# Expert tiles of 256 places with the second layer's weight halves in one product, norms applied by ScalarE, and zero rows stored at the end of a slot's transfers

## The chip, the cores and the metric

One core of a Trainium2 chip runs the whole program. The metric is the device time of one execution in microseconds (us).

## What is computed

Two layers on x (32 sequences of 100 places, 256 wide), each with cross attention to a context of 1444 places and a feed-forward part; every part adds its result to x after a norm over the 256 channels:

```
x = x + L0_xattn(layernorm(x), ctx)       # 16 heads of 16, softmax over 1444
x = x + L0_ffn(layernorm(x))              # gated, 688 wide, weights from a table of 16 values
x = x + L1_xattn(layernorm(x), ctx)       # linear maps with inputs and weights rounded to 8 bits
x = x + L1_ffn(layernorm(x))              # 12 experts, 640 wide, each place takes its best 3
# an expert: relu(x @ w1[e] + b1[e]) @ w2[e] + b2[e], times a mean gate w_e
```

All 3200 places go through 3 experts each, 9600 pairs of place and expert.

## The kernel before, in words

**Number format.** fp32 values are split into a bf16 part and the bf16 rest, and a product is made of three bf16 products (high by high, high by low, low by high; `TERMS`).

**Attention passes.** Both attention layers and the first feed-forward part run as 32 passes, one per sequence, software-pipelined by hand. A pass has two slots of 48 steps g: slot A (`slot_a(b)`) does the layer 0 attention of sequence b as its main work and prepares layer 1 of sequence b-1 at its side; slot B does the layer 1 attention of b-1 as main work and prepares layer 0 of b+1. In each step PE makes scores (`scores`, line 671), the products with the values (`values`, lines 690 and 692), a piece of K or V for the side job (`chunk`, lines 711 and 716, addresses fixed), and score rows whose maximum DVE takes (`maxima`, line 738; DVE's reduction, line 1354). ACT takes the exponentials, POOL their bf16 rest (line 1203). The order on every engine is written out by step numbers in the tables `PE_A`, `DVE_B`, `POOL_AT` and the like. The side job's maxima begin at step 17 of a slot and need all 18 pieces of its `khat`. The scores of steps 0 and 24 need the row maxima, which DVE writes to `m_parts` (line 1376) and SP's queue moves into three partitions of `qhat` (`load_max`, line 506).

**SP's queue.** Nearly all transfers are issued from SP, in one order: in slot A the `qhat` loads of the side job (lines 482, 484), the context, 18 `khat` loads (line 498), the zero rows (`zero_rows`, line 513: 345 rows of 1 KB from three partitions into `xd_dram`, the buffer in which the expert stage later finds its places), `x_res` (533), the store of x3 (536), and `m_parts` twice; in slot B the next `qhat` loads, `x_q` (548), the store of the split context (`c_dram`, 464), `khat` and so on.

**Norms.** DVE takes mean and variance, POOL raises the variance to -1/2 (`power`, line 1207), and DVE applies both over 100x256 (`norm_apply`, line 1420), three times a pass: `x_q` at step 3 of slot A, x1 at step 14 and x2 at step 32 of slot B.

**Expert stage.** After the passes the kernel sorts the pairs by expert into tiles of 128 places, each tile of one expert; with every expert's last tile filled up there are at most `CT` = 86. Each of the 3 x 25 scatters of POOL (line 1269) writes 128 rows into `xd_dram`. Then for every tile t: SP loads it (line 621), PE transposes it (930), makes the first layer in five chunks of 128 hidden channels, six products each (941), ACT adds the bias and cuts at zero (1168), POOL makes the bf16 rest (1274), and PE makes the second layer: one bias product (950) and 15 products of 256 columns (955), after the next tile's first layer. DVE evacuates (1720) and SP stores. The weights of all experts lie in SBUF; the expert's number is in a register, loaded for four tiles at a time, and a product whose operand depends on it has an operation of PE's sequencer ahead of it. At last POOL gathers the results of each place (line 1280), DVE adds them up, and the output leaves.

Of the kernel before, what the change touches and what calls it, by code (L numbers as in the profile page):

```python
# [26 lines left out]
F32 = mybir.dt.float32  # L27
# [46 lines left out]
ACT_A = {'q0T': 7, 'q0N': 10, 'o1T': 13}  # L74
ACT_B = {'oT': 9, 'y1T': 15, 'ffn0': 21, 'ffn1': 23, 'ffn2': 26, 'q1T': 37, 'q1N': 44}
# [101 lines left out]
def program(nc, a, out, ctx, sem, sems):  # L177
# [6 lines left out]
    yd_dram = nc.dram_tensor("yd_dram", (CT * 128, D), F32, kind="Internal").ap()  # L184
# [50 lines left out]
    rstd = sb(p1, "rstd", [S, 1], F32)  # L235
# [128 lines left out]
    ln_rstd = {k: sem(f"ln_rstd_{k}") for k in ("q0", "ffn", "q1")}  # L364
    steps = ("oT", "wo", "y1T", "ffn0", "ffn1", "ffn2", "down", "q1T", "q1", "q1N",
# [4 lines left out]
    dv = {k: sem(f"dv_{k}") for k in ("y1", "h0", "h1", "h2", "x1", "x2", "q1i", "q1n", "q1lo", "o1i", "x3", "y0", "q0n", "q0lo")}  # L370
# [5 lines left out]
    e_in = sem("e_in")  # L376
# [3 lines left out]
    y_hi = sem("y_hi")  # L380
    disp = sem("disp")
    cst = sem("cst")
    tick = sem("tick")

    e = {k: sem(f"e_{k}") for k in ("var", "routed", "yT_mm", "yT", "logits", "exp", "b2_in", "acc", "small")}
# [7 lines left out]
    def hid_at(t, i):  # L393

        c = i % 2 * 128
        return bank[(GROUPS * t + i // 2) % 4][:, c:c + 128]
# [25 lines left out]
    def _(sp):  # L422
# [92 lines left out]
        def slot_a(b):  # L515
# [5 lines left out]
            if exists(side):  # L521
# [8 lines left out]
                zero_rows(side)  # L530
# [8 lines left out]
            if exists(side):  # L539
                load_max(1, side, 0)  # L540

# [43 lines left out]
        for dst, src in ((wr[:, :, :], a["Wr"].rearrange("(k p) e -> p k e", p=128)),  # L585
# [4 lines left out]
            sp.dma_start(dst, src).then_inc(e_in, 16)  # L590
# [18 lines left out]
        for k in range(3):  # L609
            sp.dma_start(b2p[k * E:(k + 1) * E, :], b2_k[:, k, :]).then_inc(e["b2_in"], 16)  # L610
# [8 lines left out]
        def load_slots(t):  # L619
            wait(sp, e["yT_mm"], NT + t - 3 if t >= 4 else 0)  # L620
            sp.dma_start(yin[t % 4], xd_dram[t * 128:(t + 1) * 128, :]).then_inc(w_in[t % 4], 16)
# [3 lines left out]
        for t in range(CT):  # L625
            sp.wait_ge(o_ev, W_DVE + t + 1)
            sp.dma_start(yd_dram[t * 128:(t + 1) * 128, :], o_sb[t % 4]).then_inc(x_io[t % 4], 16)
            if t + 4 < CT:
                load_slots(t + 4)
# [8 lines left out]
    def _(te):  # L638
# [253 lines left out]
        te.wait_ge(e_in, 16 * N_SMALL)  # L892
# [9 lines left out]
        te.wait_ge(cst, N_CST)  # L902
# [10 lines left out]
        te.wait_ge(e["b2_in"], 48)  # L913
# [11 lines left out]
        def turn_slots(t):  # L925
# [3 lines left out]
            for c in range(4):  # L929
                last = te.transpose(tb[:, c * 128:(c + 1) * 128], yin[t % 4][:, c * 128:(c + 1) * 128], identb[:, :])  # L930
            last.then_inc(e["yT_mm"], 1)

        def hidden(t):
            te.wait_ge(e["yT"], NT + t + 1)
            n = of_tile[t]
            for i in range(HT):
                q = GROUPS * t + i // 2
                if i % 2 == 0 and q >= 4:
                    te.wait_ge(h_done, 2 * E + chunks_of(q - 4))
                for j, (k, pw, py) in enumerate(TERMS):  # L940
                    last = te.matmul(hid_at(t, i), w1a[:, n, pw, k * HID + i * 128:k * HID + i * 128 + 128],  # L941
                                     yTt[t % 2][:, (2 * py + k) * 128:(2 * py + k + 1) * 128], start=(j == 0), stop=(j == 5))
                last.then_inc(h_mm, 1)

        def back(t):
            te.wait_ge(lo_done, 10 + W_POOL + t + 1)
            wait(te, o_ev, W_DVE + t - 1 if t >= 2 else 0)
            n = of_tile[t]
            o = bank[4 + t % 2][:, 0:D]
            te.matmul(o, oh[:, n, :], b2p[:, :], start=True, stop=False)  # L950
# [848 lines left out]
```

## Time and profile before

| | us |
|---|---|
| median of 3 runs | 5787.94 |
| lowest and highest | 5779.48, 5789.49 |
| the profiled execution | 5800.47 |
| its span | 5798.7 |
| attention passes, up to | about 4850 |
| scatters and first loads, up to | 5056.9 |
| expert tiles, up to | 5673 |
| gathers and output, up to | 5798.7 |

A row of the profile gives an engine, a line of the kernel, the operation and its tiles as out<-in, how often it ran, how long it was busy and how long the engine stood idle ahead of it, with what ended that idle time. PE is TensorE's products, PEld its weight loads, DVE VectorE, ACT ScalarE, POOL GpSimd, SPq SyncE's transfer queue. A transfer's duration in SP's queue is the time of issuing it, not that of the data.

### The profile page before, as it was taken

What the parts mean: (1) busy time and instruction counts of PE and PEld (TensorE: products, weight loads), DVE (VectorE), ACT (ScalarE), POOL (GpSimd) and SP (SyncE); (2) the same over time, 40 slices, a digit from 0 to 9 for tenths busy, and PEclk for the clock granted to TensorE, in tenths of its full rate; (3) what the DMA queues carried; (4) which work ended last, traced back from release to release, by engine and by line L of the source; (5) the groups of instructions that cost most, each with busy time, mean ns of one, the idle gap of its engine ahead of it and who ended that gap; (6) DMA issues with size and microseconds to landing.
All of it is one profiled execution on the core that took longest, in us unless ns stands there. A gap on an engine that the chain in (4) does not pass through costs nothing.

```text
span 5798.7 us, 125240 instructions
## 1 busy us (share of the span) xinstructions
PE 4561.5 (79%) x48185; PEld 3300.5 (57%) x48185; DVE 3722.6 (64%) x6751; ACT 2474.3 (43%) x5133; POOL 3127.6 (54%) x3450
## 2 busy tenths in 40 slices
PE   2368888888888888888888888888888874199993
PEld 1236666666666666666666666666666643066662
DVE  6957777777777777777777777777777756211113
ACT  0334555444544445445544554455544433122220
POOL 1516666666666666666666666666666646611115
PEclk7579999999999899989998998999989885599995
DMA  3253333334433333333333333343443322411113
GB/s 78 93 116 75 75 75 75 76 76 85 81 81 78 77 76 75 79 75 79 75 79 75 75 75 76 81 84 78 81 79 76 65 35 81 150 38 38 40 38 94
DMA packets 394204, 440.23 MB, mean 76 GB/s; under 512 B 103164, under 2 KB 369748, under 8 KB 389524
## 3 DMA queue, kind: packets, MB, share of 16 engines
q1 hardware_dynamic: 382900, 394.03, 32.0%
q10 hardware_dynamic: 3520, 18.48, 1.1%
q0 software_dynamic: 7200, 19.67, 1.0%
q8 instruction: 398, 6.52, 0.5%
q14 instruction: 186, 1.52, 0.1%
HBM read 177.39 MB, written 92.57 MB: 47 GB/s over the span
## 4 chain that ended last, share of the span: by engine, by line
PE 47%; DVE 26%; POOL 10%; DMA 6%; issue 5%; SPq 4%; ACT 2%; DVEq 0%; POOLq 0%; ACTq 0%
DVE mx L1354 9%; PE bank L738 7%; POOL rest L1203 7%; PE bank L716 6%; PE bank L941 6%; PE bank L671 6%; PE bank L711 5%; DMA qhat<-m_parts 4%; PE bank L690 4%; PE bank L955 3%; PE bank L806 3%; DVE y L1420 3%; PE bank L755 2%; PE bank L692 2%; DVE k_parts L1382 2%
## 5 line engine op out<-in xcount | busy, mean ns | idle before, releaser
L1203 POOL TENSOR_TENSOR rest<-probs 128x400 bf16<-128x400 f32 x3072 | 2741.5, 910 | 1824.2 <-ACT probs L998 1819.6
L1354 DVE TENSOR_REDUCE mx<-bank 100x1 f32<-100x482 f32 (+1 forms) x3072 | 1907.8, 651 | 795.1 <-PE bank L738 786.0
L998 ACT ACTIVATE probs<-bank 128x400 f32<-128x400 f32 x3072 | 1517.8, 504 | 1930.0 <-PE bank L671 1888.7
L738 PE MATMUL bank<-khat,qhat 128*100 128x482 bf16 (+1 forms) x3072 | 1211.9, 420 | 488.1 <-DVE mx L1354 401.0
L671 PE MATMUL bank<-qhat,khat 128*128 128x200 bf16 x6144 | 1128.4, 269 | 208.8 <-DMA qhat<-m_parts 199.7
L690 PE MATMUL bank<-v_mem,probs 128*128 128x33 bf16 (+1 forms) x12288 | 1209.4, 184 | 73.4 <-POOL rest L1203 65.5
L692 PE MATMUL bank<-v_mem,rest 128*128 128x33 bf16 (+1 forms) x12288 | 1178.6, 179 | 0.0
L690 PEld LDWEIGHTS bank<-v_mem,probs 128*128 128x128 bf16 (+1 forms) x12288 | 971.5, 100 | 260.0 <-POOL rest L1203 136.6
L692 PEld LDWEIGHTS bank<-v_mem,rest 128*128 128x128 bf16 (+1 forms) x12288 | 877.0, 100 | 65.3 <-issue 0.5
L671 PEld LDWEIGHTS bank<-qhat,khat 128*128 128x128 bf16 x6144 | 585.4, 107 | 498.6 <-issue 274.8
L738 PEld LDWEIGHTS bank<-khat,qhat 128*100 128x100 bf16 x3072 | 361.4, 128 | 666.0 <-DVE mx L1354 562.3
L716 PE MATMUL bank<-wv,c_parts 128*128 128x256 bf16 x4608 | 693.1, 292 | 1.7 <-DVE v_mem L1386 1.5
L711 PE MATMUL bank<-c_parts,wk 128*128 128x512 bf16 x2304 | 633.3, 386 | 23.0 <-DVE c_parts L1392 12.2
L716 PEld LDWEIGHTS bank<-wv,c_parts 128*128 128x128 bf16 x4608 | 482.9, 107 | 107.6 <-issue 9.9
L1274 POOL TENSOR_TENSOR arena<-arena 128x640 bf16<-128x640 f32 x86 | 107.7, 1253 | 518.5 <-ACT arena L1168 518.5
L1168 ACT ACTIVATE arena<-bank,b1a 128x128 f32<-128x128 f32 x430 | 139.7, 365 | 563.4 <-PE bank L941 562.9
L1382 DVE SCALAR_TENSOR_TENSOR k_parts<-bank,bk,k_parts 128x512 bf16<-128x512 f32 x384 | 285.0, 742 | 136.1 <-ACT k_parts L1014 136.1
L1720 DVE COPY arena<-bank 128x256 f32<-128x256 f32 x86 | 36.5, 425 | 518.8 <-PE bank L955 518.8
L941 PE MATMUL bank<-arena,w1a 128*128 128x128 bf16 x2580 | 359.2, 234 | 2.2
L711 PEld LDWEIGHTS bank<-c_parts,wk 128*128 128x128 bf16 x2304 | 218.6, 101 | 159.2 <-DVE k_parts L1382 14.8
L1021 ACT ACTIVATE v_mem<-bank 128x512 bf16<-128x512 f32 x384 | 239.4, 623 | 160.5 <-PE bank L716 144.5
L941 PEld LDWEIGHTS bank<-arena,w1a 128*128 x2580 | 245.1, 97 | 107.2 <-issue 6.9
(242 smaller groups left out, 4202.2 us busy)
## 6 DMA issues: line engine op xcount, KB each, us to landing
khat<-k_parts SPq DMA_DIRECT2D x1152, 128.0 KB, 6.1
c_dram<-c_parts SPq DMA_DIRECT2D x32, 1536.0 KB, 6.4
c_parts<-c_dram SPq DMA_DIRECT2D x96, 512.0 KB, 4.1
ctx_t<-in_ctxT SPq DMA_DIRECT2D x32, 1444.0 KB, 6.3
v_mem<-in_mask ACTq DMA_DIRECT2D x32, 564.1 KB
arena<-in_w SPq DMA_DIRECT2D x24, 640.0 KB, 5.8
xd_dram<-zeros SPq DMA_DIRECT2D x32, 345.0 KB
arena<-xd_dram SPq DMA_DIRECT2D x86, 128.0 KB, 2.1
```

The lines of the kernel that those rows point to most:

```text
L671: last = te.matmul(o, khat[l][:, j, (t + n) * 128:(t + n + 1) * 128], qhat[l][:, j, :, :].rearrange("p s q -> p (s q)"), start=not masked, ...
L690: te.matmul(o, pb[0:r, 2 * c + 1:2 * c + 256:2], v, start=(t + n == 0 and s == 0), stop=False, skip_group_check=True)
L692: last = te.matmul(o, rest[0:r, g % 4, c:c + 128], v, start=False, stop=(t + n == KT - 1), skip_group_check=True)
L711: last = te.matmul(kv_bank[i % 2][:, :], wk[l][:, pw, k, s * 128:s * 128 + 128], c_parts[:, pc, k, c * 512:c * 512 + 512], start=(n == 0), ...
L716: last = te.matmul(kv_bank[i % 2][:, half * D:(half + 1) * D], c_parts[:, pc, k, t * 128:t * 128 + 128], wv[l][:, pw, k, :], start=(n == 0 ...
L738: te.matmul(o, qhat[l][:, j, s, :], khat[l][:, j, c * MC:c * MC + n], start=not masked, stop=True).then_inc(m_mm[l], 1)
L941: last = te.matmul(hid_at(t, i), w1a[:, n, pw, k * HID + i * 128:k * HID + i * 128 + 128], yTt[t % 2][:, (2 * py + k) * 128:(2 * py + k + ...
L998: nc.scalar.activation(probs[:, g % 4, 0:4 * S], sc_bank[g % 2][:, 0:4 * S], ACT.Exp).then_inc(exp_done[l], 1)
L1021: nc.scalar.activation(vhat[l][:, t:t + 2, :, 0:HD], kv_bank[i % 2][:, :].rearrange("p (n h d) -> p n h d", n=2, h=H), ACT.Copy).then_inc( ...
L1203: po.tensor_tensor(rest[:, g % 4, 0:4 * S], probs[:, g % 4, 0:4 * S], hi, ALU.subtract).then_inc(res_done[l], 1)
L1354: ve.tensor_reduce(mx3[:, h, s * 4 + jj, c:c + 1], mx_bank[u % 2][0:S, 0:min(MC, T - c * MC)], AX.X, ALU.max).then_inc(m_red[l], 1)
L1382: ve.scalar_tensor_tensor(k_parts[:, s, 1, c * 512:c * 512 + 512], kv_bank[i % 2][:, :], bk[l][:, s:s + 1], k_parts[:, s, 0, c * 512:c * 5 ...
```

## The change

**Expert tiles of 256.** `TW` = 256 gives `CT` = 49 tiles of two halves of 128. A product of the first layer has 256 columns in place of 128. In the second layer, per half, the high part of the hidden values meets both halves of `w2` in one product of 512 columns (all of a PSUM bank, columns 256 to 511 the low weights' share), the low part the high weights in one of 256; ACT copies the first 256 columns to SBUF and DVE adds the other 256. The tile buffers move from `arena` to the memory of `acc`, and the buffers in `arena` are twice as wide.

```diff
-CT = (TOPK * B * S + 127 * E) // 128
-ZERO_ROWS = 3 * (-(-CT * 128 // (3 * B)))
+TW = 256
+SUBS = TW // 128
+CT = (TOPK * B * S + (TW - 1) * E) // TW
+ZERO_ROWS = 3 * (-(-CT * TW // (3 * B)))
...
                 for j, (k, pw, py) in enumerate(TERMS):
                     last = te.matmul(hid_at(t, i), w1a[:, n, pw, k * HID + i * 128:k * HID + i * 128 + 128],
-                                     yTt[t % 2][:, (2 * py + k) * 128:(2 * py + k + 1) * 128], start=(j == 0), stop=(j == 5))
+                                     yTt[t % 2][:, 2 * py + k, :], start=(j == 0), stop=(j == 5))
...
         def back(t):
             te.wait_ge(lo_done, 10 + W_POOL + t + 1)
-            te.matmul(o, oh[:, n, :], b2p[:, :], start=True, stop=False)
-            hi = hid[t % 2].rearrange("p i c -> p (i c)").bitcast(BF16)
-            for i in range(HT):
-                for j, (part, pw) in enumerate(((0, 0), (0, 1), (1, 0))):
-                    h = hid_lo[t % 2][:, i * 128:(i + 1) * 128] if part else hi[:, 2 * i * 128 + 1:2 * (i + 1) * 128:2]
-                    last = te.matmul(o, h, w2a[:, n, pw, i * D:(i + 1) * D], start=False, stop=(i == HT - 1 and j == 2))
-            last.then_inc(o_mm, 1)
+            for h in range(SUBS):
+                n = t * SUBS + h
+                wait(te, o_ev, W_DVE + n - 1 if n >= SUBS else 0)
+                o = bank[4 + h]
+                for i in range(HT):
+                    c = i * TW + h * 128
+                    te.matmul(o[:, :], hi[:, 2 * c + 1:2 * (c + 128):2], w2a[:, e_t, :, i * D:(i + 1) * D], start=(i == 0),
+                              stop=(i == HT - 1), skip_group_check=True)
+                    te.matmul(o[:, 0:D], hid_lo[t % 2][:, c:c + 128], w2a[:, e_t, 0, i * D:(i + 1) * D], start=False, stop=False,
+                              skip_group_check=True)
+                te.matmul(o[:, 0:D], oh[:, e_t, :], b2p[:, :], start=False, stop=True, skip_group_check=True).then_inc(o_mm, 1)
...
+        def evac_hi(t):
+            for h in range(SUBS):
+                ac.wait_ge(o_mm, n + 1)
+                nc.scalar.activation(o_hi[h], bank[4 + h][:, 0:D], ACT.Copy).then_inc(e["exp"], 1)
...
         def evac_out(t):
-            ve.tensor_copy(o_sb[t % 4], bank[4 + t % 2][:, 0:D]).then_inc(o_ev, 1)
+            for h in range(SUBS):
+                ve.tensor_tensor(o_sb[n % 4], bank[4 + h][:, D:2 * D], o_hi[h], ALU.add).then_inc(o_ev, 1)
```

**Norms on ScalarE.** DVE computes one column, shift = -mean x rstd, where it applied the norm, and ACT applies y = rstd x src + shift.

```diff
+ACT_A = {'y0': 4, 'q0T': 7, 'q0N': 10, 'o1T': 13}
+ACT_B = {'oT': 9, 'y1': 14, 'y1T': 15, 'ffn0': 21, 'ffn1': 23, 'ffn2': 26, 'y2': 32, 'q1T': 37, 'q1N': 44}
...
+        def normed(key, src, b, done):
+
+            ac.wait_ge(ln_shift[key], b + 1)
+            nc.scalar.activation(y[:, :], src[:, :], ACT.Identity, scale=rstd[:, ln_col[key]],
+                                 bias=shift[:, ln_col[key]]).then_inc(done, 1)
...
-        def norm_apply(src, key, b):
+        def norm_shift(key, b):
             ve.wait_ge(ln_rstd[key], b + 1)
-            return ve.tensor_scalar(y[:, :], src[:, :], mv[:, 0:1], rstd[:, 0:1], ALU.subtract, ALU.mult)
+            ve.scalar_tensor_tensor(shift[:, ln_col[key]], mv[:, 0:1], -1.0, rstd[:, ln_col[key]],
+                                    ALU.mult, ALU.mult).then_inc(ln_shift[key], 1)
```

**Zero rows.** They are issued last in slot A, and there are 393 where 345 were.

```diff
                 load_khat(1, side)
-                zero_rows(side)
...
             if exists(side):
                 load_max(1, side, 0)
+                zero_rows(side)
```

Some semaphores are merged into others that count on (`e_in` and `b2_in` into `attn_weights`, `y_hi` into `h_done`, `cst` into `pool_pro`).

**Order on PE, second layer of a tile.** An ISA row is the sequencer's register operation, a MATMUL row the product, with partitions x columns of its result. Before, its first products:

```order
L950 ISA
L950 MATMUL bank<-b2p,oh 128x256
L955 ISA
L955 MATMUL bank<-w2a,arena 128x256
L955 ISA
L955 MATMUL bank<-w2a,arena 128x256
```

and with the change, the last products of a half:

```order
L965 ISA
L965 MATMUL bank<-w2a,arena 128x512
L967 ISA
L967 MATMUL bank<-w2a,arena 128x256
L969 ISA
L969 MATMUL bank<-b2p,oh 128x256
```

The bias product is now the last, and of three products per chunk two are left, one twice as wide; each keeps its register operation.

**Order in SP's queue, end of slot A and start of slot B.** Before:

```order
L498 DMA khat<-k_parts 16x8x512 x18
L513 DMA xd_dram<-zeros 345x1x512
L533 DMA x_res<-in_x 100x256
L536 DMA x_dram<-x 100x256
L506 DMA qhat<-m_parts 3x4x100 x4
L482 DMA qhat<-q_parts 16x8x100 x3
```

and with the change:

```order
L503 DMA khat<-k_parts 16x8x512 x18
L537 DMA x_res<-in_x 100x256
L540 DMA x_dram<-x 100x256
L511 DMA qhat<-m_parts 3x4x100 x4
L518 DMA xd_dram<-zeros 393x1x512
L487 DMA qhat<-q_parts 16x8x100 x3
```

The zero rows have moved behind the four `m_parts` transfers (two of each slot's main job and side job) and ahead of the next slot's loads.

## Rows read from the trace of the kernel before

**Rows 1.** Stretches: us; busy PE, PEld, DVE, ACT, POOL; clock; DMA share, GB/s

```profile
300.00:4570.00 4270.00, 3611.22 (x40685) 2644.27 (x40686) 3117.74 (x5747) 2111.48 (x4299) 2573.36 (x2947) 0.91 0.39 79
5059.00:5664.00 605.00, 576.45 (x4232) 400.92 (x4230) 65.64 (x168) 138.05 (x425) 106.49 (x85) 0.93 0.12 37
```

**Rows 2.** Zero rows' line, whole span: op xcount, ns min/median/max, first and last start

```profile
L513 SPq DMA_DIRECT2D xd_dram<-zeros x32: 812/835/853, 410.6 to 4748.7; - x32
```

**Rows 3.** Chain that ended last, by line (page, part 4)

```profile
DVE mx L1354 9%; PE bank L738 7%; POOL rest L1203 7%; PE bank L716 6%; PE bank L941 6%; PE bank L671 6%; PE bank L711 5%; DMA qhat<-m_parts 4%; PE bank L690 4%; PE bank L955 3%; PE bank L806 3%; DVE y L1420 3%; PE bank L755 2%; PE bank L692 2%; DVE k_parts L1382 2%
```

**Rows 4.** Groups of 5060 to 5660: busy us, mean ns | idle

```profile
L941 PE MATMUL bank<-arena,w1a 128*128 128x128 bf16 x2531 | 352.5, 234 | 2.1
L955 PE MATMUL bank<-w2a,arena 128*128 x1245 | 197.4, 300 | 0.3
L1274 POOL TENSOR_TENSOR arena<-arena 128x640 bf16<-128x640 f32 x84 | 105.2, 1253 | 506.4 <-ACT arena L1168 506.4
```

**Rows 5.** Timeline of PE, 5305 to 5320: start us, us, instructions [idle before]

```profile
5305.50 0.38 PE L930 MATMUL bank<-identb,arena 128*128 128x128 bf16 x4
5305.73 4.23 PE L941 MATMUL bank<-arena,w1a 128*128 128x128 bf16 x30
...
5310.09 2.19 PE L955 MATMUL bank<-w2a,arena 128*128 x15
5313.66 0.38 PE L930 MATMUL bank<-identb,arena 128*128 128x128 bf16 x4 [1.37 <-issue]
```

**Rows 6.** Line 941, its operations in PE's sequencer (PEldq), 5060 to 5660

```profile
L941 PEldq FUSED_REGOPS  x2530: 51/55/60, 5060.0 to 5659.9; - x195
```

**Rows 7.** Chain in order of time, attention pass, fixed addresses: start us, us, what

```profile
2007.17 0.66 PE bank L711 x3
...
2036.39 0.65 PE bank L716 x6
```

**Rows 8.** Group of the passes, 1000 to 4000, ACT with 264 columns

```profile
L1004 ACT ACTIVATE o_raw<-bank 100x264 f32<-100x264 f32 x85 | 32.9, 387 | 2.5 <-PE bank L692 0.3
```

**Rows 9.** Timeline of SP's queue, slot A of a pass

```profile
2101.59 0.84 SPq L513 DMA_DIRECT2D xd_dram<-zeros  x1
2102.47 4.22 SPq L533 DMA_DIRECT2D x_res<-in_x  x1
```

**Rows 10.** Tile m_parts, 2100 to 2130

```profile
L506 SPq DMA_DIRECT2D qhat<-m_parts x2: 1870/2501/3132, 2110.4 to 2113.5; - x2
L1376 DVE COPY m_parts<-bank x1: 188/188/188, 2108.9 to 2108.9; 24x100 bf16<-24x100 bf16 x1
```

**Rows 11.** Timeline of PE, same pass

```profile
2119.72 0.49 PE L671 MATMUL bank<-qhat,khat 128*128 128x200 bf16 x2 [6.99 <-DMA qhat<-m_parts]
```

**Rows 12.** Waits, whole span: total us, times, longest

```profile
PE bank L671 <- DMA qhat<-m_parts: 199.7, 64, 8.4
```

**Rows 13.** Stretches, as rows 1

```profile
2011.00:2031.00 20.00, 16.10 (x180) 10.64 (x175) 16.61 (x26) 9.78 (x19) 11.34 (x14) 1.00 1.05 207
2112.00:2118.00 6.00, 0.73 (x7) 0.40 (x5) 1.90 (x4) 0.19 (x1) 2.28 (x3) 0.92 0.13 28
```

**Rows 14.** Timeline of SP's queue, slot B of the pass before

```profile
2004.72 1.91 SPq L482 DMA_DIRECT2D qhat<-q_parts  x3
...
2011.57 14.15 SPq L498 DMA_DIRECT2D khat<-k_parts  x18
```

**Rows 15.** DMA issues (page, part 6): xcount, KB each, us to landing

```profile
khat<-k_parts SPq DMA_DIRECT2D x1152, 128.0 KB, 6.1
```

**Rows 16.** Timeline of PE, slot B, first side maxima

```profile
2035.80 0.59 PE L738 MATMUL bank<-khat,qhat 128*100 128x482 bf16 x2
```

**Rows 17.** Groups of the passes, 1000 to 4000, norms on DVE

```profile
L1420 DVE TENSOR_SCALAR y<-x,mv,rstd 100x256 f32<-100x256 f32 x43 | 95.5, 2220 | 0.0
L1420 DVE TENSOR_SCALAR y<-x_q,mv,rstd 100x256 f32<-100x256 f32 x21 | 19.7, 940 | 4.9 <-POOL rstd L1207 4.9
L1416 DVE TENSOR_SCALAR veps<-mv 100x1 f32<-100x1 f32 x64 | 9.8, 154 | 2.2
```

More of the change, by code:

```diff
@@ L364, in program @@
     ln_rstd = {k: sem(f"ln_rstd_{k}") for k in ("q0", "ffn", "q1")}
+    ln_shift = {k: sem(f"ln_shift_{k}") for k in ("q0", "ffn", "q1")}
+    ln_col = {k: slice(i, i + 1) for i, k in enumerate(("q0", "ffn", "q1"))}
     steps = ("oT", "wo", "y1T", "ffn0", "ffn1", "ffn2", "down", "q1T", "q1", "q1N",
@@ L393, in hid_at @@
     def hid_at(t, i):
-        c = i % 2 * 128
-        return bank[(GROUPS * t + i // 2) % 4][:, c:c + 128]
+        c = i % 2 * TW
+        return bank[(GROUPS * t + i // 2) % 4][:, c:c + TW]
     def chunks_of(q):
@@ L928, in turn_slots @@
             tb = bank[6 + t % 2][:, :].bitcast(BF16)
-            for c in range(4):
-                last = te.transpose(tb[:, c * 128:(c + 1) * 128], yin[t % 4][:, c * 128:(c + 1) * 128], identb[:, :])
+            for h in range(SUBS):
+                for c in range(4):
+                    last = te.transpose(tb[:, c * TW + h * 128:c * TW + (h + 1) * 128], yin[t % 4][:, h, c * 128:(c + 1) * 128],
+                                        identb[:, :])
             last.then_inc(e["yT_mm"], 1)
@@ L1136, in _ @@
                 ac.wait_ge(e["routed"], n // 5 + 1)
-                nc.scalar.activation(y_rows[:, n:n + 5, 0:D], X[:, n:n + 5, :], ACT.Copy).then_inc(y_hi, 1)
+                nc.scalar.activation(y_rows[:, n:n + 5, 0:D], X[:, n:n + 5, :], ACT.Copy).then_inc(h_done, 1)
             ac.wait_ge(e["yT_mm"], n + 1)
@@ L1159, in _ @@
         ac.sem_inc(tick, 1)
+        def evac_hi(t):
+            for h in range(SUBS):
+                n = t * SUBS + h
+                ac.wait_ge(o_mm, n + 1)
+                wait(ac, o_ev, W_DVE + n - 1 if n >= SUBS else 0)
+                nc.scalar.activation(o_hi[h], bank[4 + h][:, 0:D], ACT.Copy).then_inc(e["exp"], 1)
         for t in range(CT):
@@ L1163, in _ @@
                                                                       min_val=0, max_val=E - 1)
-            wait(ac, o_mm, t - 1)
+            wait(ac, o_mm, SUBS * (t - 1))
             for i in range(HT):
@@ L1680, in _ @@
         link(ve.tensor_tensor(w_e[:, 0, :], bank[5][:, 0:E], w_e[:, 1, :], ALU.mult))
-        link(ve.tensor_scalar(tl[:, :], bank[5][:, E:2 * E], 1.0 / 128.0, 127.0 / 128.0 - 0.5 + 1.0 / 256.0, ALU.mult, ALU.add))
+        link(ve.tensor_scalar(tl[:, :], bank[5][:, E:2 * E], 1.0 / TW, (TW - 1) / TW - 0.5 + 0.5 / TW, ALU.mult, ALU.add))
         link(ve.tensor_scalar(tl[:, :], tl[:, :], MAGIC, -MAGIC, ALU.add, ALU.add))
@@ L1714, in evac_slots @@
             wait(ve, h_mm, (t - 1) * HT if t >= 2 else 0)
-            ve.tensor_copy(yTt[t % 2], bank[6 + t % 2][:, :].bitcast(BF16)[:, 0:512]).then_inc(e["yT"], 1)
+            ve.tensor_copy(yTt[t % 2].rearrange("p c t -> p (c t)"), bank[6 + t % 2][:, :].bitcast(BF16)[:, :]).then_inc(e["yT"], 1)
         def evac_out(t):
-            ve.wait_ge(o_mm, t + 1)
-            ve.wait_ge(x_io[t % 4], 16 + 16 * (t // 4))
-            ve.tensor_copy(o_sb[t % 4], bank[4 + t % 2][:, 0:D]).then_inc(o_ev, 1)
+            for h in range(SUBS):
+                n = t * SUBS + h
+                ve.wait_ge(e["exp"], 2 + n + 1)
+                ve.wait_ge(x_io[n % 4], 16 + 16 * (n // 4))
+                ve.tensor_tensor(o_sb[n % 4], bank[4 + h][:, D:2 * D], o_hi[h], ALU.add).then_inc(o_ev, 1)
         evac_slots(0)
@@ L1759 @@
 N_CST = 7
+N_PRO = 5
 def kernel(**inputs):
```

123 lines of the change are left out of this document (66 added, 57 removed).

## The prediction

> **What bounds it now.** Read first the stretches of the span [rows 1]: there are two long stages, the attention passes (32, one each 140 us by the first and the last zero rows [rows 2]; PE is busy 85% of the stretch at a granted clock of 0.91) and the expert tiles (605 us, of which PE is busy 576). The other engines have room: DVE is busy 73% in the passes, and in the expert stage DVE, ACT and POOL stay under a quarter. The chain by line [rows 3] then tells which waits stand between PE's work: PE lines lead, and two entries are none of PE, `DMA qhat<-m_parts` with 4% and `DVE y L1420` with 3%. The change touches both, and the expert tiles.
>
> The profiled execution took 5800.5 us, 0.2% above the median of the runs, 5787.9. My sum is made against 5800.5, and the same difference is taken off the median. A difference under about 0.2% can't be told from none here.
>
> **Expert tiles: 86 of 128 places become 49 of 256** (98 halves, 12 more than before, since each expert's last tile is filled up to 256). The stage runs at PE's pace: 85 tiles in 605 us (425 activations at five a tile [rows 1]), 7.12 us each, so 86 x 7.12 = 612 us. Where that goes is in the groups and the timeline of the stage [rows 4, 5]. The 30 products of 128 columns of the first layer are busy 352.5 us in 2531, 139 ns each; the 15 of 256 columns of the second take 2.19 us, 146 ns each (159 in the mean of the stage). Twice the columns cost almost nothing: these products are not bound by columns. In front of each stands a register operation of PE's sequencer, 55 ns [rows 6], that builds the address from the tile's expert. In the attention passes, where addresses are fixed, six products of 256 columns take 0.65 us, 110 ns each, and three of 512 columns 0.66 us, 220 ns each [rows 7]. So a product with a register costs about 140 ns or its columns, whichever is more.
>
> - First layer after: 30 products of 256 columns at 146 = 4.4 us a tile (139 to 159: 4.2 to 4.8).
> - Second layer after, per half: five products of 512 columns and five of 256 in turn, and the bias row. By columns 5 x (220 + 110) = 1.65, bias 0.146, so 1.8 us; two halves 3.6 us. If the 256-column ones still cost 146, 3.95.
> - Transposes: four take 0.23 us until the first layer starts (5305.50 to 5305.73 [rows 5]); eight, 0.46.
> - The load of four experts' registers stops PE for 1.37 us every fourth tile [rows 5]: 0.35 a tile, and 13 loads in place of 22.
>
> That is 8.8 us. The same sum for a tile before (30 x 0.139 + 16 x 0.146 + 0.23 + 0.35) is 7.1, as measured, so 8.8 x 49 = 432 us. Gain 180 us; less at the ends: POOL's remainder of the last tile doubles (1.25 us now [rows 4]), the last activations and a second evacuation are longer and the first loads carry twice the bytes, all exposed, some 5 us. **Minus 175 us**; bounds minus 134 (4.8 and 3.95 in the sum: 9.7 a tile) and minus 185. What covers the rest: each tile POOL has one remainder of 2.5 us, and ACT five activations and two copies of 256 columns at about 0.39 [rows 8], 2.7 us against 8.8 of PE. A tile's second layer comes after the next tile's first layer, so the 2.5 us of POOL have 4.4 to hide in. Without that cover the stage would grow by up to 49 x 2.5 = 120 us.
>
> On wide products a rule speaks for more: the Trainium skill, in "TensorE: Matmul & The Clock Gate", section "Back-to-back issue gap", gives about 131 ns for each 512-column product in a stream with weight loads, some 90 ns under the row. By that an estimate of the stage is 49 x 10 x 0.089 = 44 us less. The row decides for me.
>
> **Zero rows: moved in SP's queue, and 393 rows where 345 were.** Now SP issues them right behind the last `khat` load, and then `x_res` takes 4.22 us to issue and the two `m_parts` 3.13 and 1.87 [rows 9, 10], where other loads take about 0.6 (three in 1.91 [rows 14]). `m_parts` was ready at 2109.1 (2108.9 and 0.19 [rows 10]). PE waits 6.99 us for it, until 2119.72 [rows 11]; all such waits come to 199.7 us [rows 12], 6.2 a pass. From 2112 to 2118 the DMA engines are busy 0.13 and move 28 GB/s [rows 13]: the rest of 345 rows of 1 KB on two or three of the sixteen, in line before `m_parts`. Without them `m_parts` goes out at 2109.2 and lands about 2 us behind its second issue, near 2112.7, when PE arrives. That gives back 6.0 a pass.
>
> But the rows are now issued at the end of slot A, in the pass shown at 2004.7, ahead of the `qhat` loads, the `c_dram` store and 18 `khat` loads. Those are issued until 2025.7 [rows 14] and land some 6.1 us later [rows 15], near 2031.8. PE first needs them at 2035.80, at slot B's first side maxima [rows 16], so there is a slack of 4 us. The 345 rows took some 15 us (to just before 2119); 393 need 17, until 2022. In the best case the other engines go on, SP isn't held, and nothing is late: plus 0. In the worst SP stands the whole 17 us, `khat` is 17 late and PE waits 13: plus 13. Between them: SP got `x_res`, x3 and the two `m_parts` out in the 13.8 us behind the zero rows (2101.6 to 2115.4 [rows 9, 10]); if it then runs freely, `khat` is some 9 to 11 late, plus 5 to 7. That from 2011 to 2031 all engines are full (1.05 [rows 13]) favours lateness; that only a few are held favours the other. I take plus 3.5: a net of **minus 2.5 us a pass**.
>
> **Norms on ACT.** DVE's y takes 2.2 us in the mean twice a pass and 0.94 once, 5.4 us together; a tensor_scalar of one column takes 0.15 [rows 17], and an ACT copy of 100x264 0.39 [rows 8]. After: three columns on DVE, three ACT operations and three handovers of about 0.1, 1.9 us. All of y stands in the chain (3% of the span is 174 us, 5.4 a pass), so up to 3.5 a pass. Below, none: ACT now holds the exponentials behind it while it waits for DVE at steps 4, 14 and 32, but PE has a second score bank and ACT is under half busy in the passes [rows 1]. The part of the first norm in slot B (some 2 us) lies before the need for `khat` and is lost if `khat` is late. I take **minus 2.2 a pass**. Attention in sum: 31 passes x 4.7 = **minus 146 us**. The semaphores that were merged give and cost nothing: each counts the same events in the same order, and no engine waits for more.
>
> Sum: 5800.5 - 175 - 146 = 5479.5; against the median 5787.9 - 321 = **5467 us**.
>
> **Rivals.**
> - *The wait only changes its place.* `khat` is 9 to 11 late, the 6 us come back at slot B's first side maxima, and the first norm's gain is swallowed. Attention gives about 1 a pass, 30 us: 5787.9 - 175 - 30 = 5583. For it: 4.22 us for one issue. Against: few engines are held. Chance 33%. A rule says the same: in the Trainium skill, "DMA: Bandwidth & Descriptors", section "Why a DMA increments its semaphore by 16 and not by 1", a transfer uses the largest number of engines up to 16 that divides the slowest dimension of both sides, on these queues the lowest ones. By that, 3 partitions and 393 rows give always the same 3, and every `khat` over 16 engines has a share there. By that rule, the trace agrees (0.13 of 16 is two).
> - *All of it is won.* No lateness, 6.0 + 3.5 of norms, 9.5 x 31 = 295: 5318. For it: 4 us of slack. Against: the full engines. Chance 20%.
> - *Slower.* SP stands until the zero rows are through, and they go slower beside the other loads (20 us, not 17): PE waits 16 in slot B for the 6.2 it saves, less 1.2 of the other norms, 8.6 x 31 = 267, less 175: 5880. Its place is the first side maxima of slot B; it decides from a lateness of 17 us. Against: four DMAs went out in 13.8 us. Chance 3%.
> - *The wider tiles give nothing*, since a product of 256 columns costs 220 at the lower clock: but the granted clock in the stage is 0.93 [rows 1]. 5642, chance 1%.
>
> **Numbers.** The forecast has 43%: 5467, its own range 5400 to 5530. To leave out 2 in 10, the range reaches from the case in which all is won to the one in which the wait changes place with the smaller expert gain (134: 5624): 5330 to 5630. Faster by over 0.2% in all cases but the slower one: 0.96, same 0.01, slower 0.03.
>
> **What would show it.** An expert stage near 432 us with first-layer products at 140 to 150 ns and 512-column ones near 220; the wait of PE for `qhat<-m_parts` from 199.7 to under 30 us; a new wait of PE at slot B's first side maxima of 3 to 4 us (none: the second rival; 7 or more: the first); y gone from DVE's part of the chain and about 0.4 us on ACT. I am wrong if a tile takes over 9.6 us, or if the passes stay at 140 us.

## The result and the profile after

The changed kernel takes 5722.1 us (median of 4 runs, 5714.7 to 5727.9) against 5785.1 for the kernel before in the same comparison: ratio 0.989, interval 0.987 to 0.991. It is faster by 63 us. The forecast was 321 us faster, with a range of 5330 to 5630 us: the direction was right, and the time lies 92 us above the range. Now and then a run of any of these kernels is slow for no reason of its own; ratios and intervals, here and in the table below, leave such runs out, and medians do not.

First cut the difference at two points. The zero rows are issued once a pass, so the first and the last of them give the period of a pass; the loads of the expert tiles give the start and the length of that stage. Kernel before, then changed (operation of a tile, xcount, ns min/median/max, first and last start):

```profile
L621 SPq DMA_DIRECT2D arena<-xd_dram x86: 426/432/5300, 5045.8 to 5650.1; - x86
```

```profile
L518 SPq DMA_DIRECT2D xd_dram<-zeros x32: 712/717/727, 444.8 to 4926.6; - x32
L626 SPq DMA_DIRECT2D acc<-xd_dram x49: 427/433/5294, 5186.1 to 5565.3; - x49
```

A pass went from 139.9 us [rows 2] to (4926.6 - 444.8) / 31 = 144.6. The loads begin at 5186.1 in place of 5045.8, 140 us later, and last 379.2 us in place of 604.3, 225 less. The profiled span, 5716.9, is 82 us below the one before. So **the expert stage gave 225 us where 175 were forecast, and the passes lost 140 where 146 were to be won.**

The expert stage, windows (columns as rows 1), groups (as rows 4) and PE's timeline (as rows 5) of the changed kernel:

```profile
5200.00:5590.00 390.00, 379.08 (x2922) 267.33 (x2920) 70.96 (x145) 141.80 (x342) 113.67 (x49) 1.00 0.20 64
```

```profile
L1310 POOL TENSOR_TENSOR arena<-arena 128x1280 bf16<-128x1280 f32 x49 | 113.7, 2320 | 288.9 <-ACT arena L1201 288.9
```

```profile
5300.25 0.61 PE L938 MATMUL bank<-identb,acc 128*128 128x128 bf16 x8
5300.70 3.75 PE L950 MATMUL bank<-acc,w1a 128*128 128x256 bf16 x30
5304.41 0.39 PE L965 MATMUL bank<-w2a,arena 128*128 x1
5304.63 0.27 PE L967 MATMUL bank<-w2a,arena 128*128 x1
5304.74 0.38 PE L965 MATMUL bank<-w2a,arena 128*128 x1
...
5307.88 0.61 PE L938 MATMUL bank<-identb,acc 128*128 128x128 bf16 x8
```

Products overlap, so read their starts, not their durations. Eight transposes take 0.45 us, 30 products of the first layer 3.71 (5300.70 to 5304.41), and a pair of a 512-column and a 256-column product 0.33: 0.22 for the wide one, 0.11 for the other. This tile takes 7.6 us from transposes to transposes; over the stage, with the stops for the registers, it is 379.2 / 48 = 7.9. PE has no idle time worth a name in the tile shown: POOL's remainder (2.3 us) and ACT's copies are covered.

The passes, waits over the whole span (who waited for whom: us, times, longest us):

```profile
PE bank L745 <- issue: 447.3, 63, 14.0
ACT y L1074 <- DVE shift L1456: 208.6, 65, 7.0
PE bank L678 <- DMA qhat<-m_parts: 19.1, 33, 2.9
```

The wait for `m_parts` is gone, 199.7 us [rows 12] to 19.1. A new one has come: line 745 makes the side maxima, line 738 before, and the same wait was small there:

```profile
PE bank L738 <- issue: 71.6, 32, 13.6
```

So PE lost (447.3 - 71.6) / 31 = 12.1 us a pass at the side maxima and got 5.8 back. SP's queue shows why, from the end of slot A into slot B (start us, us, instruction):

```profile
2052.49 0.72 SPq L518 DMA_DIRECT2D xd_dram<-zeros  x1
2053.31 11.93 SPq L487 DMA_DIRECT2D qhat<-q_parts  x3
...
2067.24 3.55 SPq L487 DMA_DIRECT2D qhat<-q_parts  x3
...
2073.00 14.61 SPq L503 DMA_DIRECT2D khat<-k_parts  x18
```

The same three `qhat` loads took 1.91 us before [rows 14]; now they take 11.93, right behind the zero rows, and the next group 3.55. `khat` is reached 20.5 us after the zero rows; in the pass of rows 14 it was 6.85 us after the first `qhat` load. So it is some 13 us late. In the meantime the transfer engines are nearly idle, and only in the stretch of the `khat` loads full (windows, as rows 1):

```profile
2053.00:2065.00 12.00, 10.27 (x110) 6.45 (x111) 8.72 (x15) 6.85 (x13) 7.48 (x9) 1.00 0.18 28
2073.00:2088.00 15.00, 6.19 (x68) 4.55 (x66) 8.26 (x16) 3.79 (x8) 5.55 (x7) 0.93 1.08 241
```

And this is what PE does of it (timeline): its first side maxima come 11.5 us late, and then take 1.01 us where the ones of before took 0.59 [rows 16].

```profile
2092.74 1.01 PE L745 MATMUL bank<-khat,qhat 128*100 128x482 bf16 x2 [11.49 <-issue]
```

"issue" says that the profile saw no releaser in that instant; that it is `khat` follows from the first two experiments, which change nothing but the place and the shape of the zero rows.

The chain (by engine, then by line) has "issue" with 11%; of the norms, the shift is left in it with 1%, where y had 3% [rows 3]:

```profile
PE 50%; DVE 23%; issue 11%; POOL 10%; ACT 3%; DMA 2%; SPq 1%; POOLq 0%; DVEq 0%; ACTq 0%
PE bank L745 9%; DVE mx L1390 8%; PE bank L723 8%; POOL rest L1239 7%; PE bank L678 7%; PE bank L697 5%; PE bank L718 4%; PE bank L950 3%; PE bank L813 3%; PE bank L699 3%; PE bank L762 2%; PE bank L965 2%; DVE k_parts L1418 2%; DVE shift L1456 1%; POOL xd_dram L1305 1%
```

### The profile page after: what moved, and what is told of

It reads as the page before. It is cut to its first block, busy times and chain, and to the rows that moved or that the text cites. A ratio compares the mean times of both kernels' runs of the same rounds, so it can differ in the third digit from the quotient of the medians.

```text
span 5716.9 us, 120391 instructions
## 1 busy us (share of the span) xinstructions
PE 4326.2 (76%) x46609; PEld 3154.5 (55%) x46825; DVE 3665.1 (64%) x6726; ACT 2504.3 (44%) x5142; POOL 3156.4 (55%) x3413
## 4 chain that ended last, share of the span: by engine, by line
PE 50%; DVE 23%; issue 11%; POOL 10%; ACT 3%; DMA 2%; SPq 1%; POOLq 0%; DVEq 0%; ACTq 0%
PE bank L745 9%; DVE mx L1390 8%; PE bank L723 8%; POOL rest L1239 7%; PE bank L678 7%; PE bank L697 5%; PE bank L718 4%; PE bank L950 3%; PE bank L813 3%; PE bank L699 3%; PE bank L762 2%; PE bank L965 2%; DVE k_parts L1418 2%; DVE shift L1456 1%; POOL xd_dram L1305 1%
## 5 line engine op out<-in xcount | busy, mean ns | idle before, releaser
L745 PE MATMUL bank<-khat,qhat 128*100 128x482 bf16 (+1 forms) x3072 | 1216.9, 422 | 822.4 <-issue 447.3
L678 PE MATMUL bank<-qhat,khat 128*128 128x200 bf16 x6144 | 1123.7, 268 | 37.4 <-DMA qhat<-m_parts 19.1
L718 PE MATMUL bank<-c_parts,wk 128*128 128x512 bf16 x2088 | 590.0, 383 | 38.4 <-DVE k_parts L1418 11.3
L1027 ACT ACTIVATE k_parts<-bank,bk 128x512 bf16<-128x512 f32 x384 | 263.8, 687 | 79.0 <-PE bank L718 30.7
L1422 DVE TENSOR_TENSOR v_mem<-bank,v_mem 128x512 bf16<-128x512 f32 x384 | 263.1, 685 | 36.3 <-ACT v_mem L1034 36.2
L1310 POOL TENSOR_TENSOR arena<-arena 128x1280 bf16<-128x1280 f32 x49 | 113.7, 2320 | 288.9 <-ACT arena L1201 288.9
L1762 DVE TENSOR_TENSOR acc<-bank,arena 128x256 f32<-128x256 f32 x98 | 41.6, 424 | 307.8 <-ACT arena L1191 307.8
L1201 ACT ACTIVATE arena<-bank,b1a 128x256 f32<-128x256 f32 x245 | 104.6, 471 | 212.4 <-PE bank L950 211.8
```

The costliest lines, as they stand in the source:

```text
L678: last = te.matmul(o, khat[l][:, j, (t + n) * 128:(t + n + 1) * 128], qhat[l][:, j, :, :].rearrange("p s q -> p (s q)"), start=not masked, ...
L718: last = te.matmul(kv_bank[i % 2][:, :], wk[l][:, pw, k, s * 128:s * 128 + 128], c_parts[:, pc, k, c * 512:c * 512 + 512], start=(n == 0), ...
L745: te.matmul(o, qhat[l][:, j, s, :], khat[l][:, j, c * MC:c * MC + n], start=not masked, stop=True).then_inc(m_mm[l], 1)
L1027: nc.scalar.activation(k_parts[:, s, 0, c * 512:c * 512 + 512], kv_bank[i % 2][:, :], ACT.Identity, bias=bk[l][:, s:s + 1]).then_inc(kv_hi ...
L1422: ve.tensor_tensor(vhat[l][:, t:t + 2, :, HD:2 * HD], kv_bank[i % 2][:, :].rearrange("p (n h d) -> p n h d", n=2, h=H), vhat[l][:, t:t + 2 ...
```

## The experiments

Each was timed in 5 rounds beside the kernel before on its chip (5771.5 to 5789.2 us). "Period" is taken from the first and last zero rows; the waits are PE's over the whole span, for `m_parts` and at the side maxima ("issue").

| kernel | median us | ratio to before, interval | period us | `m_parts` us | maxima us |
|---|---|---|---|---|---|
| before | 5785.1 | | 139.9 | 199.7 | 71.6 |
| changed | 5722.1 | 0.989 (0.987 to 0.991) | 144.6 | 19.1 | 447.3 |
| 1 zero rows at old place | 5556.6 | 0.960 (0.959 to 0.961) | 139.3 | 280.5 | 63.5 |
| 2 new place, 16 partitions | 5377.2 | 0.929 (0.928 to 0.931) | 133.7 | 18.9 | 149.5 |
| 3 norms back on DVE | 5706.7 | 0.987 (0.985 to 0.988) | 143.8 | 21.2 | 377.8 |
| 4 zero rows in slot B | 5254.1 | 0.907 (0.906 to 0.908) | 129.1 | 19.7 | 70.8 |
| 5 before, zero rows moved | 5888.6 | 1.017 (1.016 to 1.019) | 142.5 | 19.4 | 332.6 |
| 6 two products per chunk | 5784.2 | 0.999 (0.997 to 1.000) | 144.8 | 19.8 | 451.8 |
| 7 as 4, norms on DVE | 5327.6 | 0.919 (0.917 to 0.922) | 131.3 | 20.3 | 71.0 |
| 8 before, zero rows in slot B | 5544.0 | 0.957 (0.956 to 0.958) | 131.3 | 18.6 | 78.3 |
| 9 as 4, 16 partitions | 5252.8 | 0.912 (0.910 to 0.913) | 129.2 | 20.6 | 70.7 |
| 10 zero rows from ACT's queue | 5680.8 | 0.985 (0.984 to 0.987) | 142.5 | 369.1 | 73.7 |

### 1. The zero rows back at their old place

```diff
                 load_khat(1, side)
+                zero_rows(side)
...
                 load_max(1, side, 0)
-                zero_rows(side)
```

> The changed kernel with the 393 zero rows issued behind the last khat load of slot A again, as before the change. Theory (three queues): the rows hold the transfers behind them, wherever they stand; here the wait for m_parts comes back (about 7 to 8 us a pass, 393 rows in place of 345) and the wait for khat in slot B (14 us a pass now) falls to 2 us. A pass then takes 141 to 142 us in place of 145.6, so about 5600 us. Rival (norms): the longer wait for khat comes from the norms on ACT, which delay the K pieces; then the wait in slot B stays and the time is 5722 or more.

5556.6 us, 165 below the changed kernel. The wait at the side maxima is back to 63.5 us and the one for `m_parts` at 280.5. That is 2.6 us a pass more than the 199.7 of the kernel before; the 48 further rows are the likely cause, but they were not tried alone. The move alone, forecast as a gain of 2.5 a pass, costs 5.2 (144.57 - 139.33).

### 2. At the new place, but from 16 partitions

```diff
-ZERO_ROWS = 3 * (-(-CT * TW // (3 * B)))
+ZERO_ROWS = 16 * (-(-CT * TW // (16 * B)))
...
-            rows = xd_dram.rearrange("(b p r) d -> b p r d", b=B, p=3)[b]
+            rows = xd_dram.rearrange("(b p r) d -> b p r d", b=B, p=16)[b]
```

> The changed kernel with the zero rows at their new place but from 16 partitions (400 rows of 1 KB, 25 to a partition) in place of 3. Theory (three queues): the same bytes leave in 3 to 5 us over sixteen engines, the qhat loads behind them are issued in 0.6 us each again, both waits are gone, a pass takes 134 to 136 us: 5722 - 31 x 10 = about 5410 us. Rival (bytes): 400 KB of stores to HBM hold the queue whatever their shape; then 5700 us. Rival (norms): no change either, 5700 us.

5377.2 us for 400 rows in place of 393. SP's queue:

```profile
2048.06 0.64 SPq L518 DMA_DIRECT2D xd_dram<-zeros  x1
2048.81 4.88 SPq L487 DMA_DIRECT2D qhat<-q_parts  x3
...
2058.64 2.05 SPq L503 DMA_DIRECT2D khat<-k_parts  x2
```

The `qhat` loads take 4.88 us in place of 11.93, `khat` comes 10.6 us after the zero rows in place of 20.5, and 298 us of the wait at the maxima go. While they run, the engines are busy 0.62 where 0.18 was seen:

```profile
2048.00:2053.70 5.70, 4.87 (x46) 3.08 (x47) 3.63 (x7) 2.48 (x5) 4.04 (x5) 1.00 0.62 75
```

The bytes are the same. It is the few engines of the three-partition transfer that the rest stands behind. The Trainium skill, "DMA: Bandwidth & Descriptors", section "Why a DMA increments its semaphore by 16 and not by 1", has the number of engines as the largest up to 16 that divides the slowest dimension of both sides: 3 there, 16 here. By that rule, the trace agrees (0.18 of 16 is 2.9). The prediction had read its 0.13, which is two engines, as the same agreement; the 0.18 is the reading that gives three.

### 3. The norms back on DVE

```diff
-                norm_shift("ffn", b)
+                norm_apply(x1, "ffn", b, dv["y1"])
...
+            ve.tensor_scalar(y[:, :], src[:, :], mv[:, 0:1], rstd[:, ln_col[key]], ALU.subtract, ALU.mult).then_inc(done, 1)
```

> The changed kernel with the norms applied by DVE again (three tensor_scalar of 100x256 a pass, none on ACT). Theory: slot B's first half is bound by the late khat loads, so the first norm's gain is lost there and only the other two count; undoing gives +0 to +2 us a pass: 5722 to 5785 us. Rival (norms cost): ACT's wait for DVE holds the exponentials, and undoing it makes the kernel faster by 1 to 4 us a pass, 5600 to 5690 us.

5706.7 us, 15 below the changed kernel, with intervals that touch (0.985 to 0.988, and 0.987 to 0.991). So in the changed kernel the norms on ACT gave nothing. The time lies between what the two readings had expected, 5722 or more and 5690 or less. Where the gain went, SP's queue and PE's timeline of this run show:

```profile
2035.87 11.93 SPq L487 DMA_DIRECT2D qhat<-q_parts  x3
```

```profile
2075.50 1.01 PE L745 MATMUL bank<-khat,qhat 128*100 128x482 bf16 x2 [9.22 <-issue]
```

With the norms on DVE the first side maxima come due 30.4 us behind the first `qhat` load (2075.50 - 9.22 - 2035.87); in the changed kernel it is 27.9 (2092.74 - 11.49 - 2053.31). ACT's norms bring PE to its wait 2.5 us sooner, and the wait grows by about as much: 447.3 - 377.8 = 69.5 us, 2.2 a pass.

### 4. The zero rows in the middle of slot B

They go behind the last `m_parts` of slot B's first half, where no load is near its due time.

```diff
-                zero_rows(side)
...
                 load_max(1, main, 1)
+                zero_rows(main)
```

> The changed kernel with the zero rows (3 partitions, 393) issued in the middle of slot B, behind its m_parts and ahead of the c_parts loads, which wait for PE anyway. Theory (three queues): the place is free of a transfer that PE waits for soon, so both waits are gone though the rows still take 17 us on three queues: a pass takes 134 to 137 us, about 5430 us. Rival (bytes): the rows cost the same anywhere, 5700 us.

5254.1 us: both waits are small, and the kernel is 8% faster than the changed one and 9% faster than the one before. A pass is 15.5 us shorter than in the changed kernel, 12.1 of them the wait at the maxima; 8 to 11 had been expected. In SP's queue:

```profile
2037.40 1.58 SPq L511 DMA_DIRECT2D qhat<-m_parts  x2
2039.01 0.72 SPq L518 DMA_DIRECT2D xd_dram<-zeros  x1
2039.84 20.66 SPq L477 DMA_DIRECT2D c_parts<-c_dram  x3
...
2074.29 1.56 SPq L511 DMA_DIRECT2D qhat<-m_parts  x2
2077.84 1.91 SPq L487 DMA_DIRECT2D qhat<-q_parts  x3
```

Behind the zero rows come three loads that nobody awaits for long, and the next small ones are 35 us off and take their usual 1.91 us. That the three loads take 20.66 us is not the zero rows' doing: they take 23.10 in the changed kernel, where no zero rows are ahead of them.

```profile
2096.43 23.10 SPq L477 DMA_DIRECT2D c_parts<-c_dram  x3
```

### 5. The kernel before with the zero rows moved, and nothing else

```diff
-                zero_rows(side)
                 ...
                 load_max(1, side, 0)
+                zero_rows(side)
```

> The kernel before with one part of the change alone: its 345 zero rows issued at the end of slot A. Theory: the move by itself costs what the passes lost, as the wait for m_parts (6 us) goes and one for khat of 10 to 12 us comes; 345 rows are 2 us shorter than 393, so 3 to 4 us a pass: 5890 to 5910 us. Rival: the 48 further rows are what makes it slower, and the move alone is neutral or a gain: 5785 us or less.

5888.6 us, **1.7% slower than before**. The wait for `m_parts` falls by 180.3 us and the one at the maxima grows by 261.0. The move is a loss by itself, with 345 rows too, and with the norms on DVE.

### 6. The second layer's high part in two products

```diff
-                    te.matmul(o[:, :], hi[:, 2 * c + 1:2 * (c + 128):2], w2a[:, e_t, :, i * D:(i + 1) * D], ...)
+                    for pw in range(2):
+                        te.matmul(o[:, pw * D:(pw + 1) * D], hi[:, 2 * c + 1:2 * (c + 128):2],
+                                  w2a[:, e_t, pw, i * D:(i + 1) * D], ...)
```

> The changed kernel with the second layer's high part in two products of 256 columns a chunk in place of one of 512 (16 products a half, as before the change); the tiles stay 256 wide. Theory: a product with a register operation costs 133 ns however wide up to 256 columns, so a half takes 16 x 0.133 = 2.1 us in place of about 1.75: 98 x 0.35 = 35 us slower, 5750 to 5765 us; of the 223 us that the tiles gave, the width gives about 190. Rival: the joined product is what gives most, and this is over 100 us slower.

5784.2 us. The loads of the tiles span 442.3 us in place of 379.2:

```profile
L626 SPq DMA_DIRECT2D acc<-xd_dram x49: 427/434/5386, 5192.5 to 5634.8; - x49
```

The 63 us for ten products more in each of 48 tiles are 0.13 us each, though no column was added; 35 had been expected. The rest is in the first layer, whose code is the same and which now takes longer (timeline of PE; from first start to first start it was 3.71 us above):

```profile
5314.86 4.09 PE L950 MATMUL bank<-acc,w1a 128*128 128x256 bf16 x30
5318.90 0.41 PE L966 MATMUL bank<-w2a,arena 128*128 x2
```

30 products in 4.04 us are 135 ns each, at a granted clock of 1.00 in both kernels. In the changed one they are 124. By the starts in the two traces the first layer takes 3.78 us in the mean of 47 tiles of the changed kernel and 4.10 here; 0.32 us in 49 tiles are 16 of the 63 us. Within the changed kernel's first layer the pace falls: two stretches of 1 us in the tile shown above, line 950 alone (us, busy PE, products that run in it, clock, DMA):

```profile
5301.70:5302.70 1.00, 1.00 (x12) 1.00 0.38 131
5303.40:5304.40 1.00, 1.00 (x8) 1.00 0.59 203
```

The first 19 of the 30 products start about 109 ns apart, the last ones 132 to 134.

### 7 and 8. The norms, and the place, with neither wait in the way

Number 7 is experiment 4 with the edit of experiment 3; number 8 is the kernel before with the edit of experiment 4.

> The changed kernel with the zero rows in the middle of slot B (the form that took 5254 us) and the norms on DVE again. With the changed kernel's late khat loads this undoing was worth 15 us faster. Theory: that was the late khat's doing, which hid the first norm's gain; here, where PE waits for no transfer, ACT's norms are worth 1 to 2 us a pass and the undoing costs 30 to 60 us: 5285 to 5315 us. Rival (norms cost): the wait of ACT for DVE's column costs more than DVE gains, and this is 10 to 30 us faster than 5254.

> The kernel before with nothing changed but the place of its 345 zero rows: in the middle of slot B. Theory: the wait for m_parts goes (6 us) and none comes, and the clock no longer falls after it, so 8 to 10 us a pass: 5785 - 31 x 9 = about 5500 us. Rival: the gain in the changed kernel needed the norms on ACT too; then 5600 us.

Number 7 takes 5327.6 us: there the norms on ACT are worth 73 us (30 to 60 had been expected), 2.3 a pass (periods 131.33 and 129.07). Number 8 takes 5544.0 (about 5500 had been expected): the place alone, in the kernel before, is worth 244 us, 8.7 a pass. Number 7 is number 8 with the tiles of 256 and their 393 zero rows, and 5544.0 - 225 = 5319 is near 5327.6: the parts add up where no wait stands between them.

The 8.7 are more than the wait for `m_parts`, which falls by 181.1 us, 5.8 a pass. The rest shows as PE's busy time and in the clock. Twenty periods of the kernel before, and twenty of number 8 (columns as rows 1):

```profile
1000.00:3798.80 2798.80, 2380.80 (x27134) 1751.93 (x27131) 2066.13 (x3809) 1393.66 (x2847) 1723.31 (x1975) 0.92 0.38 78
```

```profile
1000.00:3625.30 2625.30, 2318.46 (x26993) 1725.38 (x27130) 2063.53 (x3804) 1390.40 (x2849) 1735.84 (x1972) 0.95 0.41 82
```

For the same products PE is busy 119.0 us a pass before and 115.9 in number 8, 3.1 less, at a granted clock of 0.92 and 0.95; the other 5.6 are idle time. Where a part of the 3.1 comes from, windows of the kernel before show, the wait of rows 11 and the time behind it:

```profile
2113.00:2119.70 6.70, 0.00 (x0) 0.01 (x1) 0.90 (x2) 0.00 (x0) 1.28 (x2) 0.80 0.11 27
2119.70:2123.00 3.30, 3.28 (x29) 2.34 (x30) 0.79 (x2) 1.59 (x4) 0.85 (x1) 0.50 0.00 0
2123.00:2127.00 4.00, 4.00 (x53) 3.38 (x52) 3.17 (x6) 3.04 (x8) 2.56 (x3) 0.89 0.02 4
```

and of the changed kernel, behind the wait for `khat`:

```profile
2081.00:2092.70 11.70, 0.25 (x9) 0.15 (x6) 0.69 (x1) 0.60 (x2) 1.16 (x2) 0.72 0.97 149
2092.70:2096.00 3.30, 3.26 (x14) 2.21 (x15) 1.33 (x3) 0.50 (x1) 0.01 (x1) 0.50 0.00 0
```

PE stands idle, the granted clock falls, and the 3.3 us after the wait run at 0.50 of full speed, 1.2 GHz. Half of these, about 1.7 us, is lost on top of the wait; which stretches hold the rest of the 3.1 was not looked into.

### 9. In slot B and from 16 partitions

The edits of 2 and 4 together.

> The changed kernel with both cures: zero rows in the middle of slot B and from 16 partitions (400 rows). Theory: in the middle of slot B nothing waits for them, so the shape no longer matters: 5245 to 5260 us, as the form with the place alone (5254). Rival: the three queues still delay something there (the c_parts loads of the next pass), and this is 1 us a pass or more faster, under 5225.

5252.8 us against 5254.1: the same time. The ratios, 0.912 and 0.907, differ because the kernel before ran at 5771.5 on this chip and at 5789.2 on the other. Where nothing is due behind the zero rows, their shape doesn't matter.

### 10. The zero rows from ACT's queue

At the same moment, but issued by ACT, so that SP's own order holds nothing behind them.

```diff
-                zero_rows(side)
...
+            ac.dma_start(rows, zero.to_broadcast([3, ZERO_ROWS // 3, 2 * D])).then_inc(out_sem, 16)
```

> The changed kernel with the zero rows (3 partitions, 393) issued at the same moment, the end of slot A, but from ACT's queue, so that SP is never held. This tells apart two ways in which the rows may delay khat. Theory (SP stands): what costs is that SP can't issue the loads behind them; then the wait for khat is gone, 133 to 136 us a pass, 5350 to 5450 us. Rival (engines busy): what costs is that three DMA engines are busy for 17 us and every khat load has a share on them; then the wait stays 10 us or more and the time is 5650 us or above.

5680.8 us. SP's queue, and then ACT's:

```profile
2025.35 1.44 SPq L511 DMA_DIRECT2D qhat<-m_parts  x2
2026.89 9.86 SPq L487 DMA_DIRECT2D qhat<-q_parts  x3
2036.79 2.29 SPq L489 DMA_DIRECT2D qhat<-zeros  x1
2039.12 4.60 SPq L487 DMA_DIRECT2D qhat<-q_parts  x3
```

```profile
2025.71 0.74 ACTq L1136 DMA_DIRECT2D xd_dram<-zeros  x1
```

SP is held for 9.86 us by a transfer that isn't in its queue. `m_parts`, issued from 0.36 us ahead of the zero rows until 1.1 us behind them, also lands late, and PE waits for it at once (369.1 us in all), so the late `khat` doesn't show any more. Neither reading had expected that: the first, in which only SP's order costs, was refuted by the time (5350 to 5450 expected), and the second had the time but looked for the wait at the side maxima. At this moment another queue is no way out: what holds the others is the transfer itself, not its place in SP's order.

## Why the prediction missed

**The expert term (minus 175) was mis-sized: minus 225**, outside its own bounds of 134 and 185. (The lower bound's tile adds up to 9.6 us and not 9.7, which gives minus 139.) The stage, its bound and its cover were as said; a tile took 7.9 us, not 8.8. What failed is the step "a product with a register costs about 140 ns or its columns, whichever is more", used for each product by itself. The pairs took their columns, 0.33 us, as forecast. But the first layer took 3.78 us in the mean and not 4.4, 30 of the 50 us. Half of that is the price of 146 ns, a busy time with the end of the last product in it: in experiment 6, where no product is wide, the first layer takes 4.10 us in the mean, 137 ns for a product. The other half is the wide products, as experiment 6 shows by cutting them in two. The limit of some 133 ns is a mean over a row of products: behind wide ones the next 19 start 109 ns apart, and only then 133. That the sequencer gets them ready while a wide one runs fits this, and is a reading, not shown. The rest is in the second layer (3.47 by its starts, for 3.6), shorter stops for the registers and the ends of the stage, which were not taken apart. Joining the two products is worth 63 us in experiment 6. The prediction named 131 ns for each 512-column product in a stream (the Trainium skill, "TensorE: Matmul & The Clock Gate", section "Back-to-back issue gap"). On that rule, the trace disagrees: 0.22 us from the start of a 512-column product to the next, at full clock.

**The wait for `m_parts` (minus 6.0) was right:** minus 5.8 a pass, under the 30 us named.

**The lateness of `khat` (plus 3.5) was mis-sized, and decided the sign of the attention term:** it measured plus 12.1, near the upper bound of 13. I put SP's hold between nothing and 17 us and priced the middle, 9 to 11 late, at 5 to 7, from four DMAs that went out in 13.8 us before. Three things were wrong. The middle was too low: SP was held 10 us at the first three loads and some 3 at the next four, 13 in all. The slack was not 4 us but about 1: the first side maxima came due at 2081.2 (2092.74 - 11.49), 27.9 us behind the first `qhat` load, where it was 31.1 before [rows 14, 16]. By experiment 3, 2.5 of these 3.2 us are the first norm on ACT; the issue of the zero rows themselves (0.72), ahead of that load, is about the rest. The prediction had said that this norm's gain would be lost if `khat` is late, but not that it comes off the slack. And between "free" and "held" I averaged, though the row of 4.22 us for one issue [rows 9] spoke for held. The mechanism was that of the first rival, which moved the wait from one place to another; but it gave the passes 1 us a pass, and they lost 4.6. The sign that the prediction had named for itself, passes that stay at 140 us, is what came, and more. By the measured terms a pass changes by minus 5.8, plus 12.1 and minus 2.3, which is plus 4.0; it measured plus 4.6.

**What no case had: a long wait also costs clock.** Each of the two waits was priced at its length. Behind either, 3.3 us run at 0.50. Between the wait removed and the one added this should nearly cancel, but not in number 8, where it is part of what makes 8.7 out of 5.8.

**The norms (minus 2.2) were right in size and swallowed:** 2.3 a pass where `khat` is in time, none in the changed kernel. The first rival had said that for the first norm alone. The size is in part luck, as the working missed: a shift takes 0.81 us in the median and not 0.15 (below), and ACT waits 208.6 us for them. What was gained shows in DVE's maxima, which came sooner: from 300 to 4600, nearly all of the passes, PE waits for them 273.9 us in number 4 and 317.5 in number 7.

```profile
PE bank L745 <- DVE mx L1390: 273.9, 507, 3.7
```

```profile
PE bank L745 <- DVE mx L1384: 317.5, 506, 2.3
```

**The slower case** had the right place, with 16 us of waiting for a lateness of 20; measured are 12 for 13, and the tiles' gain more than covers it. Experiment 5 shows that side without the tiles, 101 us slower.

What stays open: why not only the data but also SP's next issues are held while the other transfer engines have room (0.18); and whether ACT's norms cost a little in the changed kernel or nothing (15 us, with intervals that touch).

## What to carry to other kernels

Moving a transfer from ahead of one load to ahead of another only moves the wait; look for the place in the period where nothing is due for its whole length, here that made 468 us over the changed kernel (5722.1 to 5254.1). A store from three partitions held what was issued right behind it here, and within a microsecond of it on another queue too: either spread it over 16 partitions or put it where nobody follows. A gain at the side of a wait for a late load is lost in that wait: look for what is late first. And a floor per instruction can be a mean over neighbours: here a wide product cost its columns, and the ones behind it ran under the floor.

## What the runs showed of the hardware

- **A one-column operation of 2 us.** The shift of a norm, 100x1, takes 148 ns at best and 2037 at worst:

```profile
L1456 DVE SCALAR_TENSOR_TENSOR shift<-mv,rstd x96: 148/810/2037, 52.6 to 4859.3; 100x1 f32<-100x1 f32 x96
```

The timeline of DVE, then of POOL, at one of them:

```profile
2075.72 2.04 DVE L1456 SCALAR_TENSOR_TENSOR shift<-mv,rstd 100x1 f32<-100x1 f32 x1
```

```profile
2075.26 2.47 POOL L1239 TENSOR_TENSOR rest<-probs 128x400 bf16<-128x400 f32 x3
```

It ends at 2077.76, and POOL's three remainders at 2077.73. Of the 96 shifts, the four that meet no remainder take 148 to 159 ns, and the others, each begun while one runs, 416 to 2037, and end within 16 ns of the end of a remainder. The Trainium skill, "SBUF — State Buffer", section "Who interferes with whom", states that a DVE instruction with two inputs in SBUF contends with a GpSimd instruction that reads SBUF, and that issue order decides who blocks. The shift has two such inputs (mean and rstd). By that rule, the trace agrees; and the shift shown stayed blocked for three remainders in a row, two of which began after it. The norm on DVE in the kernel before has the same spread: the four of its 96 runs that meet no remainder take 403 to 415 ns, and the median for x is 2264. So most of the time that ACT was to save was waiting of this kind. The shift was not tried with one input.

```profile
L1420 DVE TENSOR_SCALAR y<-x,mv,rstd x64: 405/2264/4914, 324.7 to 4715.6; 100x256 f32<-100x256 f32 x64
```

- **The granted clock behind a wait:** 0.50 for 3.3 us behind 7 us of idle PE and behind 11.5 us (windows under experiments 7 and 8).
- **The expert stage's clock:** 0.93 to 0.94 with products of 128 columns in the first layer (rows 1, experiments 5 and 8), 0.99 to 1.00 with 256 (the changed kernel and all other experiments, number 6 with its slower pace among them). Why was not looked into.
